# Filler matmuls on TensorE in every stage of a Runge-Kutta recurrence

## The chip, the cores and the metric

The kernel runs on the 8 cores of one Trainium2 chip. Each core works on 16 of the 128 sequences, and no core waits for another. The metric is the device time of the slowest core in microseconds (us).
## The reference

Two residual blocks follow each other. The first is a FitzHugh-Nagumo network of 512 units that is integrated over 64 time steps, the second an attention block over the 64 steps.

```python
def _derivative(q, p, drive, coupling, bias):
    i_couple = jnp.tanh(q) @ coupling.T
    dq = q - q ** 3 / 3.0 - p + drive + i_couple + bias
    dp = EPSILON * (q + ALPHA - BETA * p)
    return (dq, dp)
# one step is RK4: four evaluations of _derivative, each needs the one before
x = x + scan_of_q(q0=cond, p0=cond, drive=x)           # (128, 64, 512)
# adaptive RMS norm (scale and shift from cond), qkv, q and k normed per head,
# softmax attention over the 64 steps with 16 heads, o + o @ W_out
x = x + attention(x, cond)
```

## The kernel before

The 512 units lie as 4 chunks of 128 partitions, with 16 columns (sequences) a chunk. The 64 steps of 4 evaluations make 256 stages, numbered n from 0 to 255, and each stage needs the one before. In a stage, ScalarE takes tanh of the stage's state in two halves (line 832), VectorE subtracts from it the tanh that the accumulated products already stand for and writes the difference in float16 (`tanh_delta`, L1134), TensorE multiplies the difference by the couplings and adds it to sums that stay in PSUM (L556, 16 matmuls of 16 columns, called the delta products in the prediction, then one of 64 columns with the identity that keeps the account, L563), and VectorE gathers the two halves of the result into the next state (L1092). The couplings are two float16 parts: the high part multiplies the difference in each stage, the low part (`coup_lo`) only what tanh moved in a step, one quarter of it in each stage from n = 6 on (4 matmuls, the moved products). The program of TensorE is, stage by stage, `couple(n)` and then `background(n)`. `couple` waits until both halves of the state are there (`input_ready`), issues the moved products, and then the delta products, the first of which wait for VectorE (`delta_ready`).

`background(n)` puts other work of TensorE into the stages, by a schedule that is written out in lists of slots. In slots 1 to 16 two small float32 matmuls make scale and shift (L470). From slot 18 on the query, key and value projections of a tile of 8 finished steps run as matmuls of the split weights (L544, the project matmuls): 512 columns a slot, or 768 in the wide slots (all 24 slots of the first run, and 8 of each 32 later). In some slots a transposition of 128 x 128 stands beside it (L494 for the finished steps, L507 for queries and keys). A stage is called wide here where its slot has 768 project columns and narrow where it has 512. ScalarE, VectorE and GpSimd have their own background work in the same slots; ScalarE makes the split weights, squares and copies between its tanh instructions. All engines run their instructions in the order in which they are written.

Before stage 0, VectorE finds the largest coupling for a scale; TensorE spreads it over the partitions (L590) and then waits for the first tanh and for the scaled couplings. After the last stage come the rest of the last tile (L600, L494, L507, L544) and the attention over pairs of sequences (L622 to L665), called the tail. PSUM bank 0 holds half of the coupling sums in its first 32 columns; in the tail it takes products of the attention, which start anew.

Of the kernel before, what the change touches and what calls it, by code (L numbers as in the profile page):

```python
# [16 lines left out]
P = 128  # L17
# [30 lines left out]
def fhn_attention_program():  # L48
# [8 lines left out]
    B, T, N = 16, 64, 512  # L57
    C = N // P
# [52 lines left out]
    with ExitStack() as ctx:  # L111
        def sb(name, shape, dt=F32):
            return ctx.enter_context(nc.sbuf_tensor(name, shape, dt))

        def sem(name):
            return ctx.enter_context(nc.semaphore(name))

        psum = ctx.enter_context(nc.psum_tensor("psum", [P, 8, 512], F32))

        ps_couple = [psum[:, 2 * h, 0:HALF] for h in range(2)]
        ps_issued = psum[:, 4, 0:CB]
        ps_sq = psum[:, 3, 0:CB]
# [6 lines left out]
        def ps_chunk(chunk):  # L132
            return psum[:, 2 * (chunk // 2), (chunk % 2) * B:(chunk % 2 + 1) * B]
# [13 lines left out]
        ident_16 = sb("ident_16", [P, P], F16)  # L147
# [3 lines left out]
        coup_hi = sb("coup_hi", [P, C, N], F16)  # L151
# [122 lines left out]
        issued_summed, moved_ready, moved_used, ident_16_ready = (  # L274
            sem(n) for n in ("issued_summed", "moved_ready", "moved_used", "ident_16_ready"))
# [55 lines left out]
        def halves_before(d, tile):  # L331

            slots = range(QKV_AT, QKV_AT + d)
            return min(sum(3 if tile < 0 or i in WIDE_AT else 2 for i in slots), 2 * 3 * PRODUCTS)

        def at(slot):

            return [(tile, slot - SLOTS * (tile + 1)) for tile in range(LAST) if 0 <= slot - SLOTS * (tile + 1) < LASTS]
# [28 lines left out]
        XG_AT, HI_AT, LO_AT = [5, 5], [6, 7], [6, 9]  # L367
        TURN_AT, ROW_SQ_AT, MEAN_AT, ROW_AT, RMS_AT = [6, 7, 8, 9], 14, 16, 18, 18

        QKV_AT, WIDE_AT, MOVED_FROM = 10, (10, 11, 16, 17, 18, 20, 21, 22), 2  # L370
        PRODUCTS = 3 * C
        QK_COPY_AT, V_COPY_AT = [21, 22, 30, 31], [42, 43]
# [5 lines left out]
        QT_AT, KT_AT, QT_COPY_AT, KT_COPY_AT = [31, 32, 34, 35], [46, 47, 50, 51], [38, 39], [53, 54]  # L378
# [3 lines left out]
        EMB_AT, EMB_PER_SLOT, GS_AT, SHIFT_HI_AT, SHIFT_LO_AT, SHIFT_AT = 1, 2, [12, 17, 18], [14, 15, 16, 17], [15, 17, 19, 21], 18  # L382
# [76 lines left out]
        def _(pe):  # L459
            def background(slot):  # L460

                if EMB_AT <= slot < EMB_AT + 2 * C * C // EMB_PER_SLOT:

                    if slot == EMB_AT:
                        pe.wait_ge(wemb_in, 16)
                    for j in range(EMB_PER_SLOT):
                        chunk, k = divmod((slot - EMB_AT) * EMB_PER_SLOT + j, C)
                        to = (ps_shift, ps_gain)[chunk // C][:, chunk % C, :]
                        chunk = (chunk + C) % (2 * C)
                        mm = pe.matmul(to, wemb_f32[:, k, chunk * P:(chunk + 1) * P], cond_sb[:, k, :],  # L470
                                       start=(k == 0), stop=(k == C - 1))
                        if k == C - 1:
                            mm.then_inc(emb_done, 1)
                for tile, i in [(-1, slot - SHIFT_AT + QKV_AT)] + at(slot):
                    if tile >= 0 and i in TURN_AT:
                        turn(tile, [c for c in range(C) if TURN_AT[c] == i])
                    for part, slots in ((0, QT_AT), (1, KT_AT)):
                        if tile >= 0 and i in slots and not (tile == LAST - 1 and part):
                            turn_qk(tile, part, [g for g in range(G) if slots[g] == i], ps_qkv[2 * part])
                    if QKV_AT <= i and halves_before(i - QKV_AT, tile) < 2 * 3 * PRODUCTS:  # L480
                        project(tile + 1, halves_before(i - QKV_AT, tile), halves_before(i - QKV_AT + 1, tile))
# [67 lines left out]
            def couple(n):  # L549

                first, second = range(2), range(2, C)

                def products(w, x, ks, chunks, after=None, anew=False):
                    for k in ks:
                        for chunk in chunks:
                            mm = pe.matmul(ps_chunk(chunk), w[:, k, chunk * P:(chunk + 1) * P], x[:, k, :],  # L556
                                           start=(anew and k == 0 and chunk % 2 == 0), stop=(k == C - 1), skip_group_check=True)
                            if after and k == ks[0] and chunk == chunks[0]:
                                mm._wait_ge(*after)
                    return mm  # L560

                def sum_issued(x, anew=False):
                    return pe.matmul(ps_issued, ident_16[:, :], x[:, :, :].rearrange("p c b -> p (c b)"), start=anew, stop=True, skip_group_check=True)  # L563

                if n == 0:
                    pe.wait_ge(tanh_first_ready, 1)
                    pe.wait_ge(coup_hi_ready, C)
                    products(coup_hi, tanh_first, range(C), range(C), anew=True)
                    pe.wait_ge(ident_16_ready, 1)
                    sum_issued(tanh_first, anew=True)  # L570
                    for k in range(C):
                        pe.wait_ge(coup_lo_ready, k + 1)
                        products(coup_lo, tanh_first, [k], range(C))
                pe.wait_ge(input_ready, 2 * n + 2)
                t, k = divmod(n - MOVED_FROM, STAGES)
                if t >= 1:
                    mm = products(coup_lo, tanh_moved[t % 2], [k], range(C), after=(moved_ready, t))
                    if k == C - 1:
                        mm.then_inc(moved_used, 1)
                products(coup_hi, tanh_delta, first, first, after=(delta_ready, 2 * n + 1))  # L580
                products(coup_hi, tanh_delta, first, second[:1])
                products(coup_hi, tanh_delta, second, first, after=(delta_ready, 2 * n + 2)).then_inc(coupled, 1)
                products(coup_hi, tanh_delta, first, second[1:])
                products(coup_hi, tanh_delta, second, second).then_inc(coupled, 1)
                sum_issued(tanh_delta).then_inc(issued_summed, 1)
# [3 lines left out]
            pe.wait_ge(max_ready1, C + 1)  # L589
            pe.matmul(psum[:, 7, 0:1], ones[:, :], coup_max[:, C:C + 1], start=True, stop=True).then_inc(max_spread, 1)  # L590
            pe.wait_ge(ident_ready, 1)
            for n in range(INST):
                couple(n)
                background(n)
# [972 lines left out]
```

## Time and profile before

| | |
|---|---|
| median of 3 runs | 477.41 us (477.08 to 477.49) |
| profiled execution | 476.27 us, span 474.7 us on its slowest core (core 5) |
| spans of the 8 cores | 471.0 to 474.7 us |
| PE busy | 437.9 us, 92% of the span |
| DVE, ACT, POOL busy | 426.2, 324.7, 294.4 us |
| chain that ended last | PE 56%, DVE 19%, issue 9%, ACT 8% |

Busy time of TensorE counts each matmul from its start to a modelled end, and matmuls overlap: the distance between the starts of two matmuls that stand behind each other says more about the rate than the busy time. In a list in order of time, a row merges like instructions that follow each other: its first number is the start of the first one in us, the second how long the whole row lasts, and x16 how many there are. The release of an idle time stands in square brackets.

### The profile page before, as it was taken

The page shows a single profiled execution, that of the slowest core. Times are in us where ns is not written, and L with a number is a line of the kernel's source. Part 1 is how long each engine was busy: PE and PEld are TensorE (multiplying, and loading weights), DVE is VectorE, ACT ScalarE, POOL GpSimd, SP SyncE. Part 2 cuts the span into 40 slices and gives each one's busy share as a digit, 9 for nine tenths or more (in the row PEclk, how much of TensorE's full clock was granted, in tenths as well). Part 3 has the DMA queues.
Part 4 walks back from the last instruction along what each step waited for, and adds up shares of the span by engine and source line. Part 5 has one row for each costly group of instructions (what it writes and reads, how often), then busy time and mean ns, then how long its engine had stood idle before and what let it go on. Part 6 is the DMA issues. An engine that isn't in the chain of part 4 may idle for free.

```text
span 474.7 us, 22544 instructions; the slowest of 8 cores (471.0 to 474.7 us)
## 1 busy us (share of the span) xinstructions
PE 437.9 (92%) x6496; PEld 337.8 (71%) x6496; DVE 426.2 (90%) x2641; ACT 324.7 (68%) x1698; POOL 294.4 (62%) x628
## 2 busy tenths in 40 slices
PE   0498999999999999999999999999999996799995
PEld 0498778777777777777777777777787774577773
DVE  2899999999999999999999999999999976899951
ACT  1457775687879887887778687868785856365641
POOL 2338875367788688767676778677787661023343
PEclk9999999555555555555555555555555579799999
DMA  7980000000011002000200020002000102533531
GB/s 174 312 309 12 3 4 3 8 21 4 3 36 37 4 5 68 5 3 4 69 4 3 5 68 6 3 4 70 3 4 20 53 2 74 171 114 111 179 113 66
DMA packets 10411, 25.60 MB, mean 54 GB/s; under 512 B 1712, under 2 KB 1712, under 8 KB 9904
## 3 DMA queue, kind: packets, MB, share of 16 engines
q1 hardware_dynamic: 9712, 23.60, 15.8%
q8 instruction: 53, 0.87, 0.7%
q14 instruction: 70, 0.57, 0.4%
q10 hardware_dynamic: 576, 0.56, 0.4%
HBM read 15.77 MB, written 8.39 MB: 51 GB/s over the span
## 4 chain that ended last, share of the span: by engine, by line
PE 56%; DVE 19%; issue 9%; ACT 8%; DMA 4%; POOL 2%; ACTq 0%; POOLq 0%; SPq 0%; DVEq 0%
PE psum L556 19%; PE psum L544 18%; DVE psum L1111 5%; PE psum L665 5%; DVE tanh_delta L1134 4%; DVE stage_out L1092 4%; ACT qk_sq L768 2%; PE psum L622 2%; PE psum L470 2%; PE psum L642 2%; PE psum L563 2%; DMA coup_f<-coup_T 2%; PE psum L507 2%; DVE known L1145 2%; PE psum L631 2%
## 5 line engine op out<-in xcount | busy, mean ns | idle before, releaser
L556 PE MATMUL psum<-tanh_delta,coup_hi 128*128 128x16 f16 x4096 | 151.3, 175 | 5.2 <-DVE tanh_delta L1134 3.2
L556 PEld LDWEIGHTS psum<-tanh_delta,coup_hi 128*128 128x128 f16 x4096 | 129.7, 104 | 14.9 <-DVE tanh_delta L1134 6.7
L832 ACT ACTIVATE tanh_f<-stage_out 128x32 f32<-128x32 f32 x384 | 73.2, 228 | 66.7 <-DVE stage_out L1092 64.5
L556 PEld LDWEIGHTS psum<-tanh_moved,coup_lo 128*128 128x128 f16 x1000 | 61.0, 126 | 71.4 <-issue 61.2
L1092 DVE TENSOR_TENSOR stage_out<-psum,known 128x32 f32<-128x32 f32 x512 | 86.2, 191 | 5.5 <-PE psum L556 1.1
L1384 POOL TENSOR_TENSOR pd_part<-p_part,drive 128x64 f32<-128x64 f32 x192 | 59.7, 324 | 48.7 <-ACT p_part L818 48.5
L556 PE MATMUL psum<-tanh_moved,coup_lo 128*128 128x16 f16 x1000 | 77.2, 188 | 0.7 <-DVE stage_out L1092 0.4
L544 PE MATMUL psum<-wqkv_lo,xg_hi 128*128 128x512 f32 (+1 forms) x114 | 74.6, 681 | 0.0
L544 PE MATMUL psum<-wqkv_hi,xg_lo 128*128 128x512 f32 (+1 forms) x125 | 73.2, 633 | 0.0
L1111 DVE SCALAR_TENSOR_TENSOR psum<-stage_out,psum 128x64 f32<-128x64 f32 x320 | 71.5, 223 | 0.8 <-DVE stage_out L1092 0.5
L544 PE MATMUL psum<-wqkv_hi,xg_hi 128*128 128x512 f32 (+1 forms) x132 | 71.7, 608 | 0.0
L1134 DVE TENSOR_TENSOR tanh_delta<-tanh_f,psum 128x32 f16<-128x32 f32 x384 | 62.2, 186 | 1.5 <-ACT tanh_f L832 0.6
L563 PE MATMUL psum<-tanh_delta,ident 128*128 128x64 f16 x256 | 54.7, 214 | 0.0
L1394 POOL TENSOR_TENSOR head_rms<-head_eps,minus_half 128x8 f32<-128x8 f32 (+1 forms) x27 | 46.2, 1713 | 5.4 <-POOL head_eps L1390 4.8
L768 ACT ACTIVATE qk_sq<-qk_row 128x32 f32<-128x32 f32 x208 | 44.2, 213 | 0.2 <-issue 0.2
L1111 DVE SCALAR_TENSOR_TENSOR psum<-psum,pd_part 128x64 f32<-128x64 f32 x192 | 43.0, 224 | 0.7 <-issue 0.7
L1139 DVE SCALAR_TENSOR_TENSOR own<-psum,stage_out 128x64 f32<-128x64 f32 x192 | 43.0, 224 | 0.1
L1521 POOL TENSOR_TENSOR resid<-shift_rows,x_in 128x512 f32<-128x512 f32 x8 | 10.5, 1316 | 52.5 <-DVE shift_rows L1304 52.5
L1371 POOL TENSOR_SCALAR p_state<-p_raw,scaled_factors 128x64 f32<-128x64 f32 x63 | 24.6, 390 | 28.5 <-DVE p_raw L1111 27.8
L1145 DVE TENSOR_TENSOR known<-psum,own 128x64 f32<-128x64 f32 x192 | 41.4, 215 | 0.2
L851 ACT ACTIVATE psum<-stage_out 128x64 f32<-128x64 f32 x192 | 40.3, 210 | 0.1
L832 ACT ACTIVATE tanh_step<-stage_out 128x32 f32<-128x32 f32 x126 | 23.5, 226 | 23.1 <-DVE stage_out L1092 21.8
(160 smaller groups left out, 944.9 us busy)
## 6 DMA issues: line engine op xcount, KB each, us to landing
x_all<-v_scratch SPq DMA_DIRECT2D x8, 512.0 KB, 4.4
v_scratch<-v_row SPq DMA_DIRECT2D x14, 256.0 KB
wqkv_f<-w_qkv SPq DMA_DIRECT2D x1, 3072.0 KB, 25.2
x_all<-x_T SPq DMA_DIRECT2D x4, 512.0 KB, 26.2
wemb_f<-w_emb SPq DMA_DIRECT2D x1, 2048.0 KB, 16.8
x_scratch<-x_row SPq DMA_DIRECT2D x8, 256.0 KB
x_in<-x_scratch SPq DMA_DIRECT2D x8, 256.0 KB, 4.7
out<-wemb_f SPq DMA_DIRECT2D x8, 256.0 KB, 4.3
```

The costliest lines, as they stand in the source:

```text
L544: mm = pe.matmul(ps_qkv[part][:, n0:n1], a[:, c, :], w[:, c, part * N + n0:part * N + n1], start=(r == 0 and n0 == 0), stop=(r == PRODUCTS ...
L556: mm = pe.matmul(ps_chunk(chunk), w[:, k, chunk * P:(chunk + 1) * P], x[:, k, :], start=(anew and k == 0 and chunk % 2 == 0), stop=(k == C ...
L563: return pe.matmul(ps_issued, ident_16[:, :], x[:, :, :].rearrange("p c b -> p (c b)"), start=anew, stop=True, skip_group_check=True)
L768: act.activation(qk_sq[:, head // 8 % 2, head % 8 * D:(head % 8 + 1) * D], qk_row[:, head * D:(head + 1) * D], ACT.Square, accum_out=head_ ...
L832: act.activation(tanh_of(n)[:, half], stage_in(n)[:, half], ACT.Tanh, scale=to_q[s]).then_inc(tanh_f32_ready, 1)
L1092: dve.tensor_tensor(stage_out[n % STAGES][:, half], ps_couple[h], known[n % 2][:, half], ALU.add)._wait_ge(known_ready, known_count(n, h)) ...
L1111: return stt(dst, src, weight, other, ALU.mult, ALU.add)
L1134: dve.tensor_tensor(tanh_delta[:, chunks, :], by_chunk(tanh_of(n)[:, half]), issued, ALU.subtract)._wait_ge(tanh_f32_ready, 2 * n + h + 1) ...
L1139: stt(own[:, :], ps_sq, -GAIN[n % STAGES][n % STAGES], stage_in(n)[:, :], ALU.add, ALU.mult)._wait_ge(sq_ready, n + 1).then_inc(own_ready, 1)
L1145: dve.tensor_tensor(known[n % 2][:, :], base[:, n % STAGES, :], own[:, :], ALU.subtract)._wait_ge(own_ready, (STAGES - 1) * (n // STAGES) ...
L1384: pool.tensor_tensor(pd_part[:, s, :], p_part[:, s, :], drive_of(t), ALU.add).then_inc(pd_ready, 1)
L1394: pool.tensor_tensor(head_rms[:, h], head_eps[:, h], minus_half[:, 0:1].to_broadcast([P, heads]), ALU.pow).then_inc(head_rms_ready, pieces)
```

## The change

An expression names PSUM columns 128 to 511 of bank 0 as a target that is not read. Ahead of the first stage TensorE multiplies the identity by itself 36 times, 128 columns each. In stage 0 it multiplies the identity by 768 columns of the couplings ahead of each wait for a piece of `coup_lo`. In each later stage it does so with 1024 columns less those that the slot before has streamed by the function `streamed`, at most 768, in matmuls of up to 384 columns, behind the moved products and ahead of the delta products. Nothing else is changed.

```diff
+        ps_fill = psum[:, 0, 128:512]
...
+        def streamed(slot):
+
+            cols = 256 if EMB_AT <= slot < EMB_AT + 2 * C * C // EMB_PER_SLOT else 0
+            for tile, i in [(-1, slot - SHIFT_AT + QKV_AT)] + at(slot):
+                if QKV_AT <= i:
+                    cols += (halves_before(i - QKV_AT + 1, tile) - halves_before(i - QKV_AT, tile)) * N // 2
+                if tile >= 0:
+                    cols += 192 * sum(i in slots for slots in (TURN_AT, QT_AT, KT_AT))
+            return cols
...
+        STREAM, FILL_PIECE = 1024, 384
...
+                def fill(cols):
+
+                    while cols > 0:
+                        now = min(cols, FILL_PIECE)
+                        pe.matmul(ps_fill[:, 0:now], ident_16[:, :], coup_hi[:, 0, 0:now], start=False, stop=True, skip_group_check=True)
+                        cols -= now
...
                     for k in range(C):
+                        fill(2 * FILL_PIECE)
                         pe.wait_ge(coup_lo_ready, k + 1)
                         products(coup_lo, tanh_first, [k], range(C))
                 pe.wait_ge(input_ready, 2 * n + 2)
...
+                if n:
+                    fill(min(STREAM - streamed(n - 1), 2 * FILL_PIECE))
                 products(coup_hi, tanh_delta, first, first, after=(delta_ready, 2 * n + 1))
...
             pe.wait_ge(ident_ready, 1)
+            pe.wait_ge(ident_16_ready, 1)
+            for _ in range(36):
+                pe.matmul(psum[:, 6, 0:P], ident_16[:, :], ident_16[:, :], start=True, stop=True)
             for n in range(INST):
                 couple(n)
                 background(n)
```

## Rows read from the trace of the kernel before

**Rows 1.** Cores: span from first to last instruction, mean granted TensorE clock.
```profile
core 1: 471.0 us, clock 0.679
core 2: 471.0 us, clock 0.995
```

**Rows 2.** Core 5, PE in order of time: the first wide stage's end, the last wide stage.
```profile
47.43 0.32 PE L556 MATMUL psum<-tanh_moved,coup_lo 128*128 128x16 f16 x4
47.60 0.36 PE L556 MATMUL psum<-tanh_delta,coup_hi 128*128 128x16 f16 x8
...
370.00 0.57 PE L556 MATMUL psum<-tanh_delta,coup_hi 128*128 128x16 f16 x16
...
370.81 0.63 PE L544 MATMUL psum<-wqkv_lo,xg_hi 128*128 128x512 f32 x1
371.24 0.32 PE L556 MATMUL psum<-tanh_moved,coup_lo 128*128 128x16 f16 x4
371.41 0.57 PE L556 MATMUL psum<-tanh_delta,coup_hi 128*128 128x16 f16 x16
```

**Rows 3.** Core 2, PE in order of time, under a listed granted clock of 1.00.
```profile
63.36 0.63 PE L544 MATMUL psum<-wqkv_hi,xg_lo 128*128 128x512 f32 x1
63.79 0.32 PE L556 MATMUL psum<-tanh_moved,coup_lo 128*128 128x16 f16 x4
```

**Rows 4.** Core 5, PE in order of time, where the tail begins.
```profile
383.55 1.20 PE L544 MATMUL psum<-wqkv_hi,xg_hi 128*128 128x512 f32 x2
384.55 0.41 PE L507 MATMUL psum<-ident,qk_row 128*128 128x128 f32 x1
...
385.43 1.10 PE L544 MATMUL psum<-wqkv_hi,xg_hi 128*128 128x512 f32 x4
386.36 1.10 PE L544 MATMUL psum<-wqkv_lo,xg_hi 128*128 128x512 f32 x4
```

**Rows 5.** Core 5 by stretches: length, busy PE PEld DVE ACT POOL, PEclk, DMA, GB/s.
```profile
42.00:46.00 4.00, 2.57 (x51) 2.28 (x51) 3.23 (x23) 2.77 (x16) 3.68 (x9) 1.00 0.01 2
46.00:81.00 35.00, 34.79 (x552) 27.67 (x553) 33.59 (x237) 23.09 (x119) 25.69 (x58) 1.00 0.02 4
81.00:84.60 3.60, 3.39 (x70) 2.62 (x68) 3.46 (x26) 2.33 (x13) 1.05 (x4) 1.00 0.00 0
84.60:385.00 300.40, 297.38 (x4782) 224.75 (x4782) 291.16 (x2075) 231.68 (x1389) 220.21 (x481) 0.50 0.07 20
```

**Rows 6.** Core 5, PE in order of time around 81 us.
```profile
79.75 0.57 PE L556 MATMUL psum<-tanh_delta,coup_hi 128*128 128x16 f16 x16
...
81.29 0.55 PE L556 MATMUL psum<-tanh_delta,coup_hi 128*128 128x16 f16 x16
...
82.28 0.24 PE L556 MATMUL psum<-tanh_moved,coup_lo 128*128 128x16 f16 x4
82.61 0.56 PE L556 MATMUL psum<-tanh_delta,coup_hi 128*128 128x16 f16 x16
...
83.62 0.24 PE L556 MATMUL psum<-tanh_moved,coup_lo 128*128 128x16 f16 x4
83.99 0.56 PE L556 MATMUL psum<-tanh_delta,coup_hi 128*128 128x16 f16 x16
```

**Rows 7.** Core 5, PE in order of time: the last narrow stage.
```profile
380.95 0.59 PE L556 MATMUL psum<-tanh_delta,coup_hi 128*128 128x16 f16 x16
...
382.01 0.32 PE L556 MATMUL psum<-tanh_moved,coup_lo 128*128 128x16 f16 x4
382.33 0.59 PE L556 MATMUL psum<-tanh_delta,coup_hi 128*128 128x16 f16 x16
```

**Rows 8.** Core 5, PE in order of time: the first products.
```profile
11.32 0.56 PE L590 MATMUL psum<-coup_max,ones 128*128 128x1 f32 x2 [11.32 <-DVE coup_max L1231]
15.88 0.57 PE L556 MATMUL psum<-tanh_first,coup_hi 128*128 128x16 f16 x16 [4.01 <-ACT coup_hi L850]
...
17.46 0.25 PE L556 MATMUL psum<-tanh_first,coup_lo 128*128 128x16 f16 x4 [0.47 <-DVE coup_lo L1263]
```

## The prediction

> **What bounds the kernel now.** I began with the cores. Core 2 shows a granted clock of 0.995 over its span, core 1 only 0.679, and both take 471.0 us [rows 1]. Read literally, the clock is worth nothing here. So the second view was core 5's PE rows in order of time, where the start of one matmul to the start of the next shows the real rate. In the stage that starts at 370.00 the project matmul of 512 columns starts at 370.81 and the next matmul at 371.24: 0.43 us, that is 1.2 GHz, at a granted 0.50 [rows 2]. On core 2, under a granted 1.00, the same matmul also takes 0.43 us (63.36 to 63.79) [rows 3]. In the tail of core 5 four of them take 0.93 us (385.43 to 386.36), 0.233 each, the upper level [rows 4]. So core 2's column is wrong until the tail, and so is core 5's 1.00 ahead of 81 us. By the pitch, the clock is at the lower level in nearly all of the 255 stages on both cores; on core 5 it rose about 81 us and fell 3.6 us later [rows 5, 6].
>
> The Trainium skill says the same of these records (TensorE: Matmul & The Clock Gate, Seeing it yourself: on trn2 the recorded clock events have been seen to be unreliable and want a cross-check). The trace agrees: 1.00 over a pitch of 0.43 us. By the column alone the sum below would be no gain, which is a rival below; by the pitch it is a gain.
>
> A stage is a loop: 16 delta products, gather on VectorE, tanh on ScalarE, delta on VectorE, delta products again. Two kinds matter. In the last wide stage (768 project columns) TensorE has no pause: delta products 370.00, project 370.81, moved products 371.24, delta products 371.41, which is 0.17 us behind the moved ones; the first such stage ends at 47.60 in the same way [rows 2]. Stages that end with that gap of 0.17 us or less, TensorE being the bound, number 92 (from the one that ends at 47.60 to the one that starts at 370.00), 132 us in all, mean 1.436. In the narrow stage that starts at 380.95 (512 columns) moved to delta is 0.32 us: the moved products are done early, and TensorE waits for tanh [rows 7]. Of this kind there are 115 (83.99 to 380.95), mean 1.367. 28 more (44 us) are held by ScalarE's background work, and the first 18 (27 us) are start-up; with the two at full rate below the 255 take 363 us.
>
> **What the upper level is worth.** In the only full-rate stretch, 81.0 to 84.6, TensorE is busy 3.39 of 3.60 us [rows 5]. There stages with 768 columns take 1.32 and 1.38 us (81.29 to 82.61, 82.61 to 83.99), mean 1.35 [rows 6]. What is late then is the gather-tanh-delta loop, which no clock of TensorE shortens.
> - 92 TensorE-bound stages: 1.436 - 1.35 = 0.086 each, 7.9 us. A few of them also contain a ScalarE delay that stays, so I take 7.0.
> - 115 narrow stages: between nothing and 0.017 each (1.9 us). I take 1.2.
> - The 28 delayed and 18 first stages: 0. The first ones are treated below with their fill.
> - Entry of the tail: two 512-column matmuls take 1.00 us (383.55 to 384.55) where the upper level gives 0.47 [rows 4]; with the next two, 0.7 us.
> Together 8.9 us.
>
> **What the fill costs at the upper level.** By the diff's formula stages 1 to 255 get 18 fills of 768 columns (the first ones), 91 of 512, 66 of 320, 70 of 256 and 10 of 64: 100,096 columns, 364 matmuls. They stand behind the moved products and ahead of the delta products, on the one queue that the loop waits for; VectorE's gather and everything after it wait for whatever they delay. The cover is the gap just named. At full rate it is 82.28 to 82.61 and 83.62 to 83.99, 0.33 and 0.37 us; four moved products take about 0.10 of it (0.24 us busy, the tail of the last one left off) [rows 6]. A fill of 512 at the tail's pitch is 0.233: 0.10 + 0.233 = 0.33, just inside. The fill of 320 ends 0.09 us earlier. Ends: 0 and the whole 0.233 a fill (if nothing hides it, 100,096 / 512 x 0.233 = 46 us). I take 0.01 for each of the 91, 0.9 us, as the rows nearest to it leave no more than 0.01 to 0.02 over. A gain is excluded, as the delta products start no earlier for it. The 768 fills need 0.10 + 0.35 = 0.45, 0.1 over the gap, but these stages also lose a TensorE-bound part of their own; between -1.8 and +1.8 us, I take +0.5. PSUM columns 128 to 511 of that bank are read by nobody until the tail starts them anew, so no reader waits.
>
> The 36 matmuls of 128 columns ahead of stage 0: TensorE idles 4.01 us between the max matmul at 11.32 and the first products at 15.88 [rows 8]. At the lower level 128 columns are 0.43/4 = 0.107 us, 3.9 us in all, so they end near 15.5: free, and 0.3 to 0.4 late at worst. In stage 0 each fill of 768 (0.35 us) stands where TensorE idles 0.47 us for the next piece of coup_lo [rows 8]: free, if the burst has raised the clock.
>
> Sum: -8.9 + 0.9 + 0.5 = -7.5 us. Profiled execution 476.27 - 7.5 = 468.8; the median of the runs is 1.14 above it, 477.41 - 7.5 = 469.9. I forecast 470.
>
> **Does the clock stay up?** Ahead of the rise at 81 us came four stages in which a transposition on top of 768 columns left TensorE no pause (the last: 79.75 to 81.29, 1.54 us); then pauses of some 0.2 us in each stage came back, and it fell [rows 5, 6]. The fill closes most of such a pause. If the clock falls all the same, a stage at the lower level grows: 512 columns of fill are 0.43 us there and the gap hides little, so the loop becomes delta to moved 1.06, moved 0.17, fill 0.46: 1.69 [rows 7], which is without any pause too, as before that rise. So I expect falls to be short.
>
> A rule of the skill speaks against this (same page, PE-mode transpose: transposes do not count as the engine being busy for the clock). Here the only rise on core 5 inside the loop came right behind four stages with transposes, so the row speaks against the rule; with the rule, the rival on transposition stages below would be the case.
>
> **Rivals.**
> 1. The clock falls in the two stages at 42 to 46 us, where TensorE is busy 2.57 of 4 us because ScalarE is late [rows 5], and returns only near 81. Then 20 wide stages pay 0.21 for 256 columns plus 0.03, 4.8 us, and lose the 1.7 us gained there: 470 + 6.5 = 476.5.
> 2. Slower: the clock does not hold. A stage at the lower level costs some 0.28 over now (narrow 1.69 against 1.367, wide 1.41 + 0.24). It turns to a loss once about 24 of the 237 later stages run low (24 x 0.31 = 7.5). Half of them: 470 + 119 x 0.31 = 507; all, with the first 18 at 0.64 each: 470 + 74 + 12 = 556. For: the pauses do not close wholly. Against: the 1.69 us stage has no pause.
> 3. Only stages with transposes fall: the fill is cut to 320 or 64 in 76 stages. 76 x 0.33 = 25: 495.
> 4. The fill is not hidden even at the upper level, because the weights of the delta products are loaded only behind it: with half of its 46 us on the path, 470 + 23 = 493.
> 5. The clock column is right and nothing is won: 477.4. Against it the pitch.
> 6. More is won: all 255 stages at 1.35 = 344 in place of 363: 458. Against: the ScalarE delays remain.
>
> Chances: forecast 0.50, rival 1 0.17, rival 2 0.10, rival 3 0.04, rival 4 0.05, rival 5 0.05, rival 6 0.09. Within 0.2% (476.5 to 478.4, what a measurement can tell from no change) lie rival 5 and some of rival 1: 0.11. Faster: 0.50 + 0.09 + two thirds of rival 1, 0.70. Slower: 0.19. The forecast's own range is 464 to 474; with rivals 1 and 5 and half of 6 the range is 461 to 479.
>
> **What would show it.** Right: project matmuls of 512 columns that take about 0.21 us in the loop on every core; wide and narrow stages alike near 1.35; the fill inside the gap, with moved to delta at 0.35 or less; the loop from first to last delta products about 356 us instead of 363. The pitch decides, the column only where it agrees. Wrong: project pitch of 0.43 in long stretches with stages of 1.6 us or more (rivals 2, 3), or full pitch with moved to delta well above 0.40 (rival 4).

## The result, and the profile after

The changed kernel takes 489.92 us (486.62 to 494.89, 4 runs) against 477.45 for the kernel before on the same chip (477.08 to 477.77): ratio 1.0238, interval 1.0187 to 1.029. It is 2.4% slower, where I had forecast 470. Executions in which the cores of one die ran longer at a lower clock are left out of all ratios; in a kernel whose clock falls by itself such an execution can't always be told from its own falls.

The head of the page after: busy time of TensorE, its clock in 40 slices of 12.2 us on the slowest core, and the chain that ended last.

```profile
span 488.9 us, 23361 instructions; the slowest of 8 cores (477.6 to 488.9 us)
...
PE 453.4 (93%) x6904; PEld 324.6 (66%) x6904; DVE 425.5 (87%) x2641; ACT 322.0 (66%) x1698; POOL 295.1 (60%) x628
...
PEclk9655555555799999999856999999997899799999
...
PE 71%; DVE 10%; issue 8%; ACT 4%; POOL 3%; DMA 2%; POOLq 0%; ACTq 0%; DVEq 0%
```

The first digit stands ahead of the column's first change and can't be read: the 36 matmuls of the burst start 0.107 us apart there, the lower level. The clock is up for some 3 us in the second slice, down for the eight slices from the third on, and down again for short stretches later. TensorE's share of the chain rose from 56% to 71%, VectorE's fell from 19% to 10%. By stretches the slowest core shows the same in numbers (columns as in [rows 5]):

```profile
17.00:50.00 33.00, 32.62 (x432) 26.82 (x431) 23.66 (x163) 16.14 (x81) 11.49 (x31) 0.50 0.49 168
50.00:129.00 79.00, 78.53 (x1161) 59.62 (x1161) 69.01 (x474) 48.50 (x262) 45.33 (x106) 0.50 0.03 6
129.00:242.00 113.00, 108.22 (x1973) 72.64 (x1973) 110.19 (x803) 89.87 (x543) 89.08 (x193) 1.00 0.06 18
242.00:265.00 23.00, 22.91 (x344) 16.93 (x341) 20.08 (x138) 16.04 (x98) 13.21 (x31) 0.50 0.12 37
```

For 112 us TensorE is busy 111.15 us, 99%, and the clock stays at the lower level all the while; from 129 on it is busy 96% and the clock is up. So the list's busy share isn't what raises or holds it.

Cut by the starts of the delta products, the 255 intervals between stages take, in us (before: core 5, after: core 2, the slowest of its profile, and core 0, the one with the shortest span):

| stages | before, 5 | after, 2 | after, 0 |
|---|---|---|---|
| 0 to 17 | 27.1 | 36.1 | 35.7 |
| 18 | 1.4 | 1.6 | 1.6 |
| 19 to 41 | 33.7 | 37.5 | 37.3 |
| 42 to 64 | 32.2 | 37.4 | 31.6 |
| 65 to 254 | 268.9 | 268.0 | 264.5 |
| all | 363.3 | 380.7 | 370.8 |

Core 2 itself took 363.5 us in the kernel before, so its loop is 17 us longer; core 0 loses less than half of that.

The account's matmul of 64 columns tells the level in each stage (0.19 us at the upper, 0.21 at the lower). Over the 8 cores 46 to 86 of the 255 stages run at the lower one: 12 to 18 of the first 18, then on to stage 40 or 41 (two cores to 63 or 64), and then, on seven cores, for 2 to 15 stages at a time. These later falls begin at stages 131, 146, 162, 171, 187 and 237 or 238, each within two stages of one that takes 1.6 to 2.0 us. In the longest, stage 236 of core 2, TensorE waits 0.64 us for VectorE's gather, and VectorE 0.47 for a product of GpSimd; ScalarE waits too.

What each level makes of the fill stands in two wide stages, first core 2 at the lower level, then core 0 at the upper, both PE in order of time:

```profile
102.33 0.62 PE L568 MATMUL psum<-tanh_delta,coup_hi 128*128 128x16 f16 x16
...
103.62 0.32 PE L568 MATMUL psum<-tanh_moved,coup_lo 128*128 128x16 f16 x4
103.79 0.37 PE L581 MATMUL psum<-coup_hi,ident 128*128 128x256 f16 x1
103.96 0.62 PE L568 MATMUL psum<-tanh_delta,coup_hi 128*128 128x16 f16 x16
```

```profile
100.93 0.56 PE L568 MATMUL psum<-tanh_delta,coup_hi 128*128 128x16 f16 x16
101.37 0.59 PE L556 MATMUL psum<-wqkv_hi,xg_lo 128*128 128x256 f32 x2
101.93 0.24 PE L568 MATMUL psum<-tanh_moved,coup_lo 128*128 128x16 f16 x4
102.03 0.27 PE L581 MATMUL psum<-coup_hi,ident 128*128 128x256 f16 x1
102.24 0.56 PE L568 MATMUL psum<-tanh_delta,coup_hi 128*128 128x16 f16 x16
```

At the lower level the stage takes 1.63 us, 0.22 more than before [rows 2], and moved to delta is 0.34 instead of 0.17: the fill is paid. At the upper level it takes 1.31, with moved to delta at 0.31, no longer than the 0.33 and 0.37 that the kernel before has at that level without fill [rows 6]. In a narrow stage (core 0) 512 columns fit as well, moved to delta 0.35:

```profile
383.61 0.56 PE L568 MATMUL psum<-tanh_delta,coup_hi 128*128 128x16 f16 x16
...
384.62 0.24 PE L568 MATMUL psum<-tanh_moved,coup_lo 128*128 128x16 f16 x4
384.72 0.38 PE L581 MATMUL psum<-coup_hi,ident 128*128 128x384 f16 x2
384.97 0.56 PE L568 MATMUL psum<-tanh_delta,coup_hi 128*128 128x16 f16 x16
```

And this is how the clock was raised and lost at the start (core 0):

```profile
9.51 3.65 PE L616 MATMUL psum<-ident 128*128 128x128 f16 x36
13.65 0.55 PE L568 MATMUL psum<-tanh_first,coup_hi 128*128 128x16 f16 x16 [0.50 <-ACT coup_hi L875]
...
17.81 0.48 PE L581 MATMUL psum<-coup_hi,ident 128*128 128x384 f16 x2 [0.40 <-DVE stage_out L1117]
...
18.84 0.59 PE L482 MATMUL psum<-cond_sb,wemb_f 128*128 128x16 f32 x4
19.40 0.77 PE L581 MATMUL psum<-coup_hi,ident 128*128 128x384 f16 x2
19.96 0.62 PE L568 MATMUL psum<-tanh_delta,coup_hi 128*128 128x16 f16 x16
...
20.46 1.01 PE L482 MATMUL psum<-cond_sb,wemb_f 128*128 128x16 f32 x4
21.31 0.80 PE L581 MATMUL psum<-coup_hi,ident 128*128 128x384 f16 x2
21.91 0.62 PE L568 MATMUL psum<-tanh_delta,coup_hi 128*128 128x16 f16 x16
```

Two fill matmuls of 384 columns take 0.48 us at 17.81 and 0.77 at 19.40, the four of scale and shift 0.59 and then 1.01: the clock fell about 19.5 us. The stage from 19.96 to 21.91 has no idle time in it, takes 1.95 us, and the next ones, no less closed, stay at 1.95 to 2.05 up to stage 15.

### The profile page after: what moved, and what is told of

The parts are those of the page before. It is cut to its first block, busy times and chain, and to the rows that moved or that the text cites. A ratio compares the mean times of both kernels' runs of the same rounds, so it can differ in the third digit from the quotient of the medians.

```text
span 488.9 us, 23361 instructions; the slowest of 8 cores (477.6 to 488.9 us)
## 1 busy us (share of the span) xinstructions
PE 453.4 (93%) x6904; PEld 324.6 (66%) x6904; DVE 425.5 (87%) x2641; ACT 322.0 (66%) x1698; POOL 295.1 (60%) x628
## 4 chain that ended last, share of the span: by engine, by line
PE 71%; DVE 10%; issue 8%; ACT 4%; POOL 3%; DMA 2%; POOLq 0%; ACTq 0%; DVEq 0%
PE psum L568 27%; PE psum L556 18%; PE psum L581 11%; PE psum L690 5%; PE psum L482 3%; PE psum L647 3%; DVE stage_out L1117 2%; PE psum L575 2%; DMA bias_col<-bias_c 2%; DVE psum L1136 2%; PE psum L667 1%; DVE tanh_delta L1159 1%; PE psum L519 1%; PE psum L656 1%; POOL pd_part L1409 1%
## 5 line engine op out<-in xcount | busy, mean ns | idle before, releaser
L568 PEld LDWEIGHTS psum<-tanh_delta,coup_hi 128*128 128x128 f16 x4096 | 133.3, 100 | 42.1 <-DVE tanh_delta L1159 29.8
L568 PE MATMUL psum<-tanh_delta,coup_hi 128*128 128x16 f16 x4096 | 148.9, 172 | 1.3 <-DVE tanh_delta L1159 0.6
L1117 DVE TENSOR_TENSOR stage_out<-psum,known 128x32 f32<-128x32 f32 x512 | 82.7, 189 | 23.2 <-PE psum L568 20.2
L568 PEld LDWEIGHTS psum<-tanh_moved,coup_lo 128*128 128x128 f16 x1000 | 50.6, 106 | 76.2 <-issue 69.7
L581 PE MATMUL psum<-coup_hi,ident 128*128 128x384 f16 (+4 forms) x372 | 100.5, 324 | 0.4 <-DVE stage_out L1117 0.4
L568 PE MATMUL psum<-tanh_moved,coup_lo 128*128 128x16 f16 x1000 | 66.0, 175 | 10.3 <-DVE stage_out L1117 3.4
L556 PE MATMUL psum<-wqkv_lo,xg_hi 128*128 128x512 f32 (+1 forms) x114 | 55.8, 515 | 0.0
L556 PE MATMUL psum<-wqkv_hi,xg_lo 128*128 128x512 f32 (+1 forms) x125 | 54.9, 484 | 0.0
L556 PE MATMUL psum<-wqkv_hi,xg_hi 128*128 128x512 f32 (+1 forms) x132 | 54.0, 468 | 0.5 <-ACT xg_hi L819 0.5
L575 PE MATMUL psum<-tanh_delta,ident 128*128 128x64 f16 x256 | 50.6, 198 | 0.0
```

The source lines that it names most:

```text
L556: mm = pe.matmul(ps_qkv[part][:, n0:n1], a[:, c, :], w[:, c, part * N + n0:part * N + n1], start=(r == 0 and n0 == 0), stop=(r == PRODUCTS ...
L581: pe.matmul(ps_fill[:, 0:now], ident_16[:, :], coup_hi[:, 0, 0:now], start=False, stop=True, skip_group_check=True)
L1117: dve.tensor_tensor(stage_out[n % STAGES][:, half], ps_couple[h], known[n % 2][:, half], ALU.add)._wait_ge(known_ready, known_count(n, h)) ...
```

## The experiments

The kernel before took 476.96 us beside e1 to e4, 477.31 beside e5 to e8 and 477.24 beside e9 to e11; each ratio is against the runs beside it. A time is the median of all executions of a run, a ratio that of the means of those that count. Stages are counted here by the start of their delta products, so that the fill that a diff puts ahead of stage 19 lengthens interval 18.

**e1_burst_only**: the fill of stages 1 to 255 goes, burst and stage 0's fill stay.

```diff
-                if n:
-                    fill(min(STREAM - streamed(n - 1), 2 * FILL_PIECE))
```

> The fill of stages 1 to 255 is taken out; the 36 matmuls ahead of stage 0 and the fill of stage 0 stay. Theory A (the loss is made where the fill meets the lower clock: 0.64 us a stage in the first 18, about 0.22 in the stages of 768 columns and 0.25 in those of 512): without fill no stage grows and the clock falls back to the lower level at about 20 us, so 477.4 within 0.7 us, stages as before the change. Rival B (the burst and the fill of stage 0 delay the start): some 2 us or more over 477.4. Rival C (the fill lengthens the loop at either level): also 477.4, so this run does not tell A from C.

Measured 477.67, ratio 1.0022 (1.0003 to 1.0042). The burst costs 0.4% at most, and perhaps next to nothing; what the change loses, it loses in the fill of the later stages. The clock is up for the first three stages on core 0 and then gone, and the 255 intervals are as before.

**e2_late_fill**: the fill starts at stage 19.

```diff
-                if n:
+                if n > 18:
```

> The fill begins at stage 19 in place of stage 1; the burst and stage 0 stay. Theory A: the first 18 stages go back from 2.05 to 1.42 us, some 10 to 11 us less than the changed kernel; stages 19 to about 41 (or 64 on a core that misses the rise) still take 1.63 at the lower level, so 479 to 480 us. Rival C (fill costs the same at either level): 18 of 255 fills fall away, about a tenth of the cost, 488.

Measured 479.57, ratio 1.0062 (1.0029 to 1.0095). By the ratios the fill of the first 18 stages is worth some eight of the eleven us lost. What is left: stages 19 to 41 on core 0 take 37.5 us as in the kernel after, 3.8 over before, and the clock comes back only at stage 65 there, at 41 on core 2.

**e3_kick**: e2, and once, ahead of stage 19, 4608 columns.

```diff
+                    fill(12 * FILL_PIECE if n == 19 else min(STREAM - streamed(n - 1), 2 * FILL_PIECE))
```

> As the run with the late fill, and the fill of stage 19 is 4608 columns in place of 256, once. Theory A: at 1.2 GHz 4608 columns take 3.8 us, then the clock is up from about 52 us on every core and the stages of 768 columns take 1.35 in place of 1.63; the kick costs 3.8 us, gains 0.28 us in some 22 stages (6 us) and more on cores that missed the rise at 80 us; a core that falls later loses about 2 us. 473 to 477 us, faster than before the change. Rival C: the late-fill run plus 4 us, 483 or more, as the upper level does not pay for the fill.

Measured 474.85, ratio 0.9963 (0.9935 to 0.9991): faster than before. On core 0 the long fill stands from 46.72 to 50.24, and the account's matmul is 0.21 us ahead of it and 0.19 behind:

```profile
45.73 0.21 PE L575 MATMUL psum<-tanh_delta,ident 128*128 128x64 f16 x1
...
46.72 3.68 PE L581 MATMUL psum<-coup_hi,ident 128*128 128x384 f16 x12
50.24 0.55 PE L568 MATMUL psum<-tanh_delta,coup_hi 128*128 128x16 f16 x16
50.64 0.19 PE L575 MATMUL psum<-tanh_delta,ident 128*128 128x64 f16 x1
```

All 8 cores are at the upper level from stage 19 or 20 on, with 0 to 8 stages at the lower one later. Intervals 19 to 254 of core 0 take 327.2 us where the kernel before (core 5) took 334.7, 7.5 less; the long fill ahead of them costs 3.5 of it (4.95 against 1.43). So the gain that I had forecast is there once the clock is up; what lacked was a way to raise it.

**e4_kick_before**: e3, and from stage 19 on 256 columns more, ahead of the wait for the stage's input, into the account's bank. VectorE's next read of that bank has to come behind them, so its release goes with them.

```diff
+                if n > 18:
+                    pe.matmul(psum[:, 4, 128:384], ident_16[:, :], coup_hi[:, 0, 0:256], start=False, stop=True,
+                              skip_group_check=True).then_inc(issued_summed, 1)
                 pe.wait_ge(input_ready, 2 * n + 2)
...
-                sum_issued(tanh_delta).then_inc(issued_summed, 1)
+                mm = sum_issued(tanh_delta)
+                if not 18 < n + 1 < INST:
+                    mm.then_inc(issued_summed, 1)
```

> As the kick run, and from stage 19 on 256 more columns in each stage, ahead of the wait for the state, into PSUM bank 4, where TensorE idles about 0.2 us at the upper level (the account's release moves behind them). Theory A: free at the upper level, and the late falls (behind stages that ScalarE delays) become rarer: 1 to 3 us less than the kick run, 472 to 475. Rival C: 237 more matmuls on the queue cost something like 0.1 us each, 20 us or more over the kick run.

Measured 494.37, ratio 1.0363 (1.032 to 1.0406): a miss by some 20 us, though the clock is up nearly throughout (0.958 to 0.965 in the column). One stage of core 1 shows the place, all engines in order of time:

```profile
151.49 0.38 ACT L862 ACTIVATE tanh_f<-stage_out 128x32 f32<-128x32 f32 x2 [0.34 <-DVE stage_out L1122]
...
151.56 0.28 PE L595 MATMUL psum<-coup_hi,ident 128*128 128x256 f16 x1
...
151.95 0.29 DVE L1164 TENSOR_TENSOR tanh_delta<-tanh_f,psum 128x32 f16<-128x32 f32 x2
...
152.19 0.56 PE L568 MATMUL psum<-tanh_delta,coup_hi 128*128 128x16 f16 x16
```

tanh starts at 151.49, and VectorE's delta 0.46 us later, 0.11 behind the end of the added fill (151.84); in the same stage of e3 that distance is 0.26 (142.25 to 142.52). It is so nearly throughout: in 213 of the 236 stages from 20 on of this core the delta starts 0.10 to 0.11 us behind the end of the added fill, and 0.40 in the mean behind tanh, where e3 has 0.28. Rival C has the size, 0.1 us a stage, but not the cause: the added matmuls cost through the reader that waits for them.

So this run tested a late release, not a fill in that place: at the upper level 256 columns cost nothing behind the moved products, and 0.2 us in a stage like this where a reader waits for them.

**e5_spread_kick**: the long fill in pieces, in pauses that TensorE has ahead of stages 17 and 18 (`fill_free` is `fill` into bank 7).

```diff
+                if n == 18:
+                    fill_free(384)
                 pe.wait_ge(input_ready, 2 * n + 2)
...
+                if n in (17, 18):
+                    fill_free((1024, 640)[n - 17])
+                if n > 18:
+                    fill(7 * FILL_PIECE if n == 19 else min(STREAM - streamed(n - 1), 2 * FILL_PIECE))
```

> The one long fill of e3_kick (4608 columns ahead of stage 19) is spread over pauses that are there anyway: 1024 columns ahead of stage 17's delta products, where TensorE idles 0.9 us behind the moved products, 384 and 640 around stage 18's wait for its input (idle 0.38 and 0.49), 2688 ahead of stage 19. 4736 in all; those before stage 19 go into PSUM bank 7, which nobody reads there. Theory A (streaming raises the clock though it stands in pieces): the clock is up at stage 19 as in e3, the stage ahead of it takes 3.0 to 3.6 us instead of 4.4 to 5.2, so 1.3 to 1.8 us under e3: 473.3, between 472 and 474.3. Rival B (only a piece as long as e3's 3 to 3.8 us raises it): the clock rises only behind a stage with transposes, as in e2, and the time is 478 to 481.

Measured 473.6, ratio 0.9918 (0.9895 to 0.9942), as A has it: the stage ahead of 19 takes 3.4 to 3.6 us instead of 4.3 to 5.2, and the clock is up from stage 19 or 20 on all cores.

**e6_hold_from_burst**: burst of 44, and the early fill moved ahead of the wait, where TensorE was idle.

```diff
-            for _ in range(36):
+            for _ in range(44):
...
+                if 0 < n < 19:
+                    fill_free({1: 1024, 18: 768}.get(n, 640))
                 pe.wait_ge(input_ready, 2 * n + 2)
...
+                if n in (17, 18):
+                    fill_free((1920, 1024)[n - 17])
+                if n > 18:
+                    fill(min(STREAM - streamed(n - 1), 2 * FILL_PIECE))
```

> The kernel after with its first 18 stages filled otherwise: the burst has 44 matmuls instead of 36 (its end then meets the first products, 0.50 us of idle gone), and the fill of stages 1 to 18 stands ahead of the wait for the stage's input, in PSUM bank 7: 1024 columns ahead of stage 1 (where TensorE idled 0.40), 640 ahead of stages 2 to 17, 768 ahead of 18, and 1920 and 1024 behind the moved products ahead of stages 17 and 18. No long fill at 19. Theory A (the clock fell at 17 to 20 us because TensorE had pauses of some 0.4 to 0.5 us left around stages 0 to 2): it stays up, the first stages take 1.35 to 1.45, nothing pays for a rise, so some 3 us under e3: 471.5, between 469.5 and 473.5. Rival B (stages whose work is 16-column products and their weight loads do not hold it, pause or not): it falls by 25 us all the same, the first stages take 2.05 to 2.1, and the time is that of the kernel after, 486 to 494. In between, if it falls only at the late stages 16 and 17: 473 to 480.

Measured 481.76 (477.62 to 491.32 over eleven executions), ratio 1.0072 (1.0036 to 1.0108). In the trace, that of 485.92 us, the clock fell at stage 2 to 4 on every core, as B says, and the stages up to 15 took 1.84 to 1.99; but the time is below B's, because the fills ahead of stages 17 and 18 raised it again at 18 or 19 on all cores. TensorE still paused before the fall (0.55 us ahead of stage 1, 0.45 for a transfer), so this run alone doesn't decide between A and B.

**e7_kick_no_burst**: e3 without burst and stage 0's fill.

```diff
-            for _ in range(36):
-                pe.matmul(psum[:, 6, 0:P], ident_16[:, :], ident_16[:, :], start=True, stop=True)
...
-                        fill(2 * FILL_PIECE)
```

> e3_kick without the 36 matmuls ahead of stage 0 and without the fill of stage 0. Theory A (the clock that the burst raised is lost by 20 us and buys nothing; the burst itself lies in idle time): the same as e3 within 0.2%, 474.0 to 475.8. Rival B (the burst costs up to 0.7 us as e1's 477.67 against 476.96 may say): 0.5 to 0.9 us under e3, 474. Rival C (the burst shortens stage 0 for good): 0.5 us or more above e3.

Measured 474.11, ratio 0.9927 (0.9908 to 0.9945). Within A's bounds, and as far below e3 as rival B asks (0.74 us; by the ratios 0.4%, with intervals that just overlap). In the traces the loop is no shorter: intervals 19 to 254 take 326.3 to 328.0 us in e3 and 326.6 to 329.6 here. So the burst bought nothing, and that it costs some tenths of a per cent isn't excluded.

**e8_kick_1280**: e3 with a longer fill.

```diff
-        STREAM, FILL_PIECE = 1024, 384
+        STREAM, FILL_PIECE = 1280, 384
```

> e3_kick with 256 more fill columns in each stage from 20 on (up to the cap of 768). The prediction held that 512 columns behind the moved products just fit the gap at the upper level. Theory A (the gap is that narrow): 768 need 0.10 + 0.35 = 0.45 where 0.33 to 0.37 are open, 0.10 more in each of 91 stages, and 576 need 0.03 more in 66: about 11 us over e3, less 1 to 2 us for falls that don't happen: 484, between 481 and 487. Rival B (part of a longer fill is hidden too, because weight loads of the delta products run ahead under it): under 478, and with the late falls gone perhaps 473.

Measured 476.71, ratio 0.9975 (0.9949 to 1.0001), less than A by 7 us and within rival B's bound. From stage 19 on no core falls to the lower level at all. The price is in the narrow stages, whose fill is now 768 columns; core 0:

```profile
378.40 0.24 PE L568 MATMUL psum<-tanh_moved,coup_lo 128*128 128x16 f16 x4
378.50 0.48 PE L581 MATMUL psum<-coup_hi,ident 128*128 128x384 f16 x2
378.83 0.55 PE L568 MATMUL psum<-tanh_delta,coup_hi 128*128 128x16 f16 x16
```

Moved to delta is 0.43 instead of 0.31 to 0.37. Over stages 20 to 254 that is 4.3 us on core 0, not 11: the 90 narrow stages with 768 lose 0.065 in the mean (most of them 0.05 to 0.11), the wide ones (now 512) nothing, and two falls of 0.4 us are saved. I had the gap at 0.33 to 0.37 and the longer fill at 0.45 to its end; the delta products start 0.43 behind the moved ones.

**e9_kick_at_4**: the clock is raised ahead of stage 4, behind the pauses that e6 still had; no burst and no fill in stages 0 to 3.

```diff
+                if 4 <= n < 19:
+                    fill_free({4: 12 * FILL_PIECE, 18: 768}.get(n, 640))
                 pe.wait_ge(input_ready, 2 * n + 2)
...
+                if n in (17, 18):
+                    fill_free((1920, 1024)[n - 17])
+                if n > 18:
+                    fill(min(STREAM - streamed(n - 1), 2 * FILL_PIECE))
```

> In e6 the clock fell at 20 to 23 us again, but TensorE still paused there (0.55 us for tanh_delta, 0.45 for the transfer of wemb), so that run doesn't say which of the two it was. Here the clock is raised behind those pauses: 4608 columns ahead of stage 4's wait for its input, no burst, no fill in stage 0 to 3, then 640 columns ahead of the same wait in stages 5 to 17, and the late pauses of stages 17 and 18 filled as in e6. Theory A (only pauses lower it; work in 16-column products with their weight loads holds it as well as any): stages 5 to 15 at 1.45 or less, the clock up to stage 16 and beyond, total as e7 (the 3.5 us are paid at 4 instead of 19): 473 to 475.5. Rival B (such stages do not hold it, pause or not): it falls within a few of them, stages of 1.95 as in e6, 5 to 7 us more: 478 to 486.

The four executions took 480.52 to 488.24 us (median 487.07) against 477.24, too far apart for a ratio. The trace is that of the longest, in which core 7 lost the clock once more, from stage 25 to 64; core 2 took 472.9 us in it. Core 2, PE in order of time, at the rise and at the fall:

```profile
24.92 3.56 PE L588 MATMUL psum<-coup_hi,ident 128*128 128x384 f16 x12
28.32 0.55 PE L568 MATMUL psum<-tanh_delta,coup_hi 128*128 128x16 f16 x16
...
34.13 0.59 PE L482 MATMUL psum<-cond_sb,wemb_f 128*128 128x16 f32 x4
34.58 0.57 PE L588 MATMUL psum<-coup_hi,ident 128*128 128x384 f16 x2
34.94 0.30 PE L568 MATMUL psum<-tanh_moved,coup_lo 128*128 128x16 f16 x4
35.09 0.58 PE L568 MATMUL psum<-tanh_delta,coup_hi 128*128 128x16 f16 x16
...
35.55 1.01 PE L482 MATMUL psum<-cond_sb,wemb_f 128*128 128x16 f32 x4
36.41 0.69 PE L588 MATMUL psum<-coup_hi,ident 128*128 128x384 f16 x2
```

Stages 4 to 8 run at 1.31 to 1.40 us, at the upper level, and TensorE waits for nothing in them that the rows show (no idle stands behind any row from 24.92 to 37.05). About 34.8 us the clock falls all the same, and stage 9 takes 1.96. The stretch as one row:

```profile
24.90:37.00 12.10, 12.10 (x170) 9.30 (x171) 8.84 (x65) 5.13 (x30) 3.72 (x11) 0.91 0.80 262
```

Busy 12.10 of 12.10 us, and the clock is lost in it. Cores 1, 3, 4 and 6 do the same within a stage. So A falls: the early stages don't hold the clock, pause or not. On cores 0, 5 and 7 the 4608 columns did not even raise it before these stages began again; the account's matmul stays at 0.21 up to stage 17. The same fill ahead of stage 19, with wide stages behind it, raised it on all 8 cores in e3.

**e10_tuned**: e5 without the burst and stage 0's fill, and 768 columns in 23 stages (`MORE_AT`) around the delayed ones.

```diff
+        MORE_AT = (25, 33, 57, 65, 66, 67, 131, 132, 133, 154, 155, 162, 163, 186, 194, 202, 210, 218, 237, 238, 239, 240, 242)
...
+                    fill(7 * FILL_PIECE if n == 19 else 2 * FILL_PIECE if n in MORE_AT else min(STREAM - streamed(n - 1), 2 * FILL_PIECE))
```

> e5's spread fill without the burst (e7), and 768 instead of 320 or 512 columns in 23 stages: where the gap is over 0.5 us anyway, and behind the places where some cores lost the clock in e3 (stages 66, 132, 162, 238). e8 shows some 0.08 us for each such fill that the gap does not hide, here 14, so 1.1 us; the falls it should avoid cost the slowest core 1 to 4 us (two to seven stages of 0.25). Theory A: 472.0, between 470.8 and 473.2, with a narrower spread of cores than e5. Rival B (the falls stay, as the pause of these stages lies ahead of the fill): 473.5 to 475.

Measured 471.91, ratio 0.991 (0.9875 to 0.9945), the best of all. Four cores don't fall again behind stage 19, the others for 2 to 4 stages; in e5 every core did, for 2 to 15. The spread of the cores is not shown to be narrower: in the traced execution, the fastest of the seven, it is 3.6 us against e5's 5.8, but over the executions that count it is 3.5 to 8.1 against 4.7 to 7.4. By the intervals it can't be told from e5 or e7, only from before and after.

**e11_kick_no_fill**: e7 with nothing behind the long fill.

```diff
                 if n == 19:
                     fill(12 * FILL_PIECE)
```

> e7 without any fill behind stage 19: the long fill raises the clock once, and nothing holds it. Theory A (the pause of 0.2 to 0.3 us in each stage at the upper level loses it, as at 84.6 us in the kernel before): it falls within a few stages of 50 us and the time is that of before plus the 3.5 to 3.8 us of the fill, 480 to 481.5. Rival B (once up, the projections hold it): as e7 or 1 us better, 473 to 474.5.

Measured 480.92, ratio 1.0071 (1.0047 to 1.0095), as A has it. On core 0:

```profile
53.76 0.24 PE L568 MATMUL psum<-tanh_moved,coup_lo 128*128 128x16 f16 x4
54.12 0.56 PE L568 MATMUL psum<-tanh_delta,coup_hi 128*128 128x16 f16 x16
54.54 0.20 PE L575 MATMUL psum<-tanh_delta,ident 128*128 128x64 f16 x1
54.56 0.98 PE L556 MATMUL psum<-wqkv_lo,xg_hi 128*128 128x256 f32 x2
```

Raised at 51 us, it falls at 54.5, and the rest of the loop runs as before. Moved to delta at the upper level is 0.36 here without any fill, and stages 21 to 23 of core 2, still at that level, take 1.31, 1.34 and 1.37 us, in e7 with its fill 1.32, 1.34 and 1.38. So from stage 19 on the fill does hold the clock, and costs nothing while it is up.

## Why the prediction was wrong, by its own steps

**Reading the clock by the pitch: right.** The project matmuls start 0.43 us apart at the lower level and half of that at the upper, and stages at the upper level take 1.31 to 1.37. That before runs at the lower level in nearly all stages is what leaves a gain at all; the rival by which the column is right (477.4) falls with e3 and e10.

**What the upper level is worth: right in the loop.** I had 7.0 + 1.2 less 0.9 for the stages behind the start-up. In e10 (core 0) stages 19 to 254 take 327.7 us where before (core 5) took 334.7: 7.0. The parts fit too: in e3 the TensorE-bound stages give 7.0 and the narrow ones 1.0 with their fill.

**The fill at the upper level: right.** 512 columns fit the gap; e8 shows that 768 don't, by 0.05 to 0.11.

**The burst: right, and useless.** It costs little or nothing (e1), the clock that it raises lasts two to six stages on six of the eight cores, and leaving it out loses nothing (e7).

**The early fill: the first step that failed.** I priced the 768 columns of the first 18 stages between -1.8 and +1.8, for an upper level. The clock is down there, and they cost 9.0 us on core 2 (36.1 - 27.1), 0.5 a stage. The price stood in rival 2 (0.64 a stage), as a part of a case in which the clock is lost everywhere; I didn't ask of this stretch by itself what in its rows would hold the clock. e2 takes this fill out and gets some eight of the eleven us back.

**"So I expect falls to be short": the second, and the cause of the rest.** I argued that a stage at the lower level, stretched by its fill to leave no pause, must raise the clock again, as ahead of the rise at 81 us [rows 5, 6]. Stages 18 to 37 of the kernel after are just that, 1.60 to 1.63 us without a pause, and the clock comes back in none of them on any core. It comes back in the transposition stages 38 to 41 or right behind them on six cores, in 63 or 64, which have one too, on two. On core 0 the transposition of stage 40 runs at the lower level, that of stage 41 at the upper:

```profile
89.66 0.41 PE L506 MATMUL psum<-ident,x_tile 128*128 128x128 f32 x1
...
91.25 0.27 PE L506 MATMUL psum<-ident,x_tile 128*128 128x128 f32 x1
```

So what preceded the rise in the rows of before was not the missing pause alone but something that those four stages had besides; I read one rise on one core and took the wrong one of its traits. e9 shows the converse: without a pause, the clock falls too.

**The rivals.** Rival 2 has the sign and the mechanism: stages at 1.63 (I had 1.65 wide, 1.69 narrow) and 2.05 (1.42 + 0.64 = 2.06). With the later stages counted, 33 on core 0 and 68 on core 2, its prices give 470 + 33 x 0.31 + 12 = 492 and 503, for spans of 477.6 and 488.9. The prices are too high: between 19 and 64 core 2 loses 9.0 us in 46 stages, 0.20 each (those with a transposition get less fill), and 0.5 in each early one. It stood at 0.10 because I held the stretch for one in which falls heal themselves. Rival 1 had a fall at 42 to 46 and a return near 81; the return came about there (91 us on core 0), the fall some 23 us earlier, where the fill is dearest. The reason that it gave for the two stages, and that the sum gave for the 28 delayed ones, was a late ScalarE; the rows name VectorE. In rival 1's stretch (before, core 5) tanh starts in time at 43.03, but VectorE stands in another addition, and the delta behind it:

```profile
44.02 0.23 DVE L1074 TENSOR_TENSOR gs<-psum,b_emb_col 128x64 f32<-128x64 f32 x1 [0.77 <-PE psum L470]
44.16 0.28 DVE L1134 TENSOR_TENSOR tanh_delta<-tanh_f,psum 128x32 f16<-128x32 f32 x2
```

In 14 of the 28 VectorE's gather starts 0.62 to 0.90 us behind the first delta product, in the other 14 after 0.51 to 0.59. No term of the sum changes by it.

A rule of the Trainium skill was weighed here and set aside (TensorE: Matmul & The Clock Gate, PE-mode transpose: transposes don't count as the engine being busy for the clock). The trace still speaks against the rule: on all eight cores the clock returns in stages with transpositions (`pe.transpose`) or right behind them. The other traces say the same, with fill and without: by the account's matmul the level rises 142 times between stages 21 and 254 in the 13 traces, 128 times in a stage with a transposition and 14 times in the next, though these are 107 of the 233 stages; eight of the rises are the kernel before's. No run here takes a transposition out, so that they cause it isn't shown. What I should have taken from that row is the turn: if the rise belongs to those stages, a stage without one may not give it.

**The tail's entry: wrong in size.** I had 0.7 us. The matmuls do run faster, but the group of four then waits on ScalarE (core 0):

```profile
388.48 0.72 PE L556 MATMUL psum<-wqkv_hi,xg_hi 128*128 128x512 f32 x2
...
390.54 1.16 PE L556 MATMUL psum<-wqkv_hi,xg_hi 128*128 128x512 f32 x4 [0.53 <-ACT xg_hi L819]
```

From the last delta products (387.63) to the group of four it is 2.91 us, against 3.10 [rows 4, 7]: 0.2 gained.

## What to carry to other kernels

Filler for the clock has two prices: hidden at the upper level, paid in full at the lower one; so it belongs only where the clock is known to be up, and each stretch of the kernel has to be asked by itself whether its own work holds it. Raise the clock by a stretch of streaming next to work that holds it, as much of it as fits in pauses that are there anyway (e5: the stage takes 3.6 us in the mean over the cores instead of e3's 4.9), and not ahead of a stretch that loses it. A busy share near 100% in the list says nothing of the clock: read the level from the start-to-start distance of a known matmul, stage by stage and core by core.

## What the runs showed of the hardware

- TensorE at 99% busy for 112 us stayed at 1.2 GHz (core 2, 17 to 129 us); at 96% it stayed at 2.4 (129 to 242).
- Twelve matmuls of 384 columns (3.1 to 4.0 us) raised the clock on all cores when wide stages followed (e3), on five of eight when stages of 16-column matmuls followed (e9), which then lost it after five stages.
- Where the clock is lost and regained differs between cores and between executions of one program: 46 to 86 stages at the lower level in one profile, and 486.62 to 494.89 us over four runs, where the kernel before took 477.08 to 477.77 beside them. Over more executions it varies too: 475.21 to 478.83 in 55 of the 59 beside the experiments, 482.58 to 485.95 in four.
- In the loop the clock came back only in stages with a transposition or right behind them, 142 times of 142 in stages 21 to 254 of the 13 traces. That the transposition causes it isn't shown.
- The granted clock's column agrees with the pitch only behind its first change: e10, whose first stages run at the lower level by pitch, shows 1.00 for them and 0.99 over the span, while e5 with the burst shows 0.94 to 0.96 at nearly the same time. The Trainium skill says that these records are unreliable (TensorE: Matmul & The Clock Gate, Seeing it yourself), and the trace agrees: 0.64 to 0.65 and 0.60 to 0.62 in e11 and e1, whose loops run alike but for the long fill.
